# From the tenth group on, POOL issues a group of embedding gathers only after the preceding group has landed

**Profile.** How to read it: one execution, slowest core, us unless ns; L and a number is a source line. 1 busy time by engine, 2 the same in 40 slices (tenths; PEclk the granted TensorE clock), 3 DMA queues, 4 the chain that set the end, 5 groups by cost and what they waited for, 6 DMA issues and landing times.

```text
span 157.9 us, 2101 instructions
## 1 busy us (share of the span) xinstructions
PE 125.2 (79%) x773; PEld 105.7 (67%) x773; DVE 84.3 (53%) x162; ACT 78.1 (49%) x133; POOL 69.6 (44%) x69
## 2 busy tenths in 40 slices
PE   5999599999999999783018000999969999999994
PEld 5667277777777868582017000999869998988891
DVE  5699986989989998030010002574652631333431
ACT  3474977778999999310033002137353353335232
POOL 2388778778788887777777740000000000000000
PEclk9999969999999999999755555579999999999999
DMA  4757424555666215911211110000000000000000
GB/s 141 202 127 212 166 71 165 180 158 134 174 193 181 52 33 175 384 56 50 62 54 50 50 50 0 4 0 0 0 4 0 0 4 0 0 0 4 0 0 1
DMA packets 5049, 12.38 MB, mean 78 GB/s; under 512 B 1800, under 2 KB 2312, under 8 KB 4912
## 3 DMA queue, kind: packets, MB, share of 16 engines
q1 hardware_dynamic: 2954, 8.25, 16.4%
q0 software_dynamic: 1920, 3.94, 9.4%
q10 hardware_dynamic: 166, 0.08, 0.3%
HBM read 12.25 MB, written 0.00 MB: 78 GB/s over the span
## 4 chain that ended last, share of the span: by engine, by line
PE 66%; another core or an unknown queue 16%; DVE 6%; ACT 5%; DMA 3%; issue 2%; POOL 0%; SPq 0%; ACTq 0%; POOLq 0%; DVEq 0%
PE gram L441 17%; PE late L411 12%; PE late L412 12%; PE look L421 5%; PE gram L457 4%; DMA table<-in_tbl 3%; PE late L475 2%; PE late L476 2%; PE late L477 2%; PE gram L546 2%; DVE dots L605 2%; PE gram L550 2%; PE look L512 1%; ACT eT L628 1%
## 5 line engine op out<-in xcount | busy, mean ns | idle before, releaser
L354 POOL DMA_INDIRECT e_rows<-in_tbl,idx x60 | 68.7, 1145 | 22.7 <-issue 18.0
L441 PE MATMUL gram<-eT 128*123 128x104 f32 x256 | 33.4, 293 | 24.5 <-DVE dots L605 12.6
L441 PEld LDWEIGHTS gram<-eT 128*123 128x123 f32 x256 | 32.3, 209 | 25.5 <-issue 12.8
L411 PE MATMUL late<-onehot,table_hi 125*128 125x512 f32 x96 | 39.9, 416 | 2.5 <-ACT eT L628 1.6
L412 PE MATMUL late<-onehot,table_lo 125*128 125x512 f32 x96 | 38.2, 398 | 0.0
L775 DVE TENSOR_SCALAR onehot<-ids,row_of_partition 125x512 fp32r<-125x512 f32 x81 | 35.2, 488 | 3.8 <-PE late L412 2.1
L605 DVE COPY dots<-gram 32x208 f32<-32x208 f32 (+1 forms) x32 | 12.0, 376 | 45.5 <-remote 26.1
L628 ACT ACTIVATE dots<-gram 32x208 f32<-32x208 f32 x32 | 10.7, 334 | 44.6 <-remote 25.0
L411 PEld LDWEIGHTS late<-onehot,table_hi 125*128 125x128 f32 x96 | 18.5, 193 | 8.6 <-ACT eT L628 2.0
L412 PEld LDWEIGHTS late<-onehot,table_lo 125*128 125x128 f32 x96 | 18.6, 194 | 3.3
L628 ACT ACTIVATE table_hi<-table 125x1024 fp32r<-125x1024 f32 (+2 forms) x12 | 12.7, 1058 | 10.3 <-DMA table<-in_tbl 6.2
(11 more groups left out here) (61 smaller groups left out, 125.6 us busy)
## 6 DMA issues: line engine op xcount, KB each, us to landing
table<-in_tbl SPq DMA_DIRECT2D x6, 448.0 KB
table<-in_tbl SPq DMA_DIRECT2D x4, 560.0 KB
w_raw<-in_w SPq DMA_DIRECT2D x1, 1280.0 KB
e_rows<-in_tbl,idx POOLq DMA_INDIRECT x60
w_raw<-in_w SPq DMA_DIRECT2D x1, 512.0 KB
table<-in_tbl SPq DMA_DIRECT2D x2, 224.0 KB
table<-in_tbl SPq DMA_DIRECT2D x6, 52.0 KB
table<-in_tbl SPq DMA_DIRECT2D x4, 65.0 KB
```

The lines of the kernel that those rows point to most:

```text
L354: pool.indirect_dma_start(out=e_rows[:, t % 2, s, :], out_offset=None, in_=tables[f][:, :], in_offset=bass.IndirectOffsetOnAxis(ap=idx[:, ...
L411: pe.matmul(bank, table_hi[0:KP, i % 2, c, :], hot, start=c == 0, stop=False)
L441: last = pe.matmul(gram[0:ROWS_OUT, n % 2, q, 0:QUADS * NG_COL], eT_flat[:, b * SLOTS:b * SLOTS + ROWS_OUT], eT[:, b:b + QUADS, 0:NG_COL], ...
```

**Starting point.**

| what | value |
|---|---|
| time, median of 3 runs | 159.54 us (157.12 to 159.67) |
| profiled execution, its own time | 159.61 us |
| its span | 157.9 us |
| PE, PEld busy | 125.2, 105.7 us |
| DVE, ACT, POOL busy | 84.3, 78.1, 69.6 us |
| gathers | 60, mean 1145 ns on POOL, first and last start 6.4 and 92.1 us |

**Task.**

```python
e = jnp.stack([tbl_0[ids[:, 0]], ..., tbl_25[ids[:, 25]]], axis=1)          # (512, 26, 128)
combined = jnp.concatenate([dense[:, None, :], e], axis=1)                  # (512, 27, 128)
interactions = jnp.einsum('bfd,bgd->bfg', combined, combined)[:, iu, ju]    # pairs i < j
z = jnp.concatenate([dense, interactions], axis=1)
h = jnp.concatenate([z, dense], axis=1)
h = jnp.maximum(h @ W_top1 + b_top1, 0.0)
h = jnp.maximum(h @ W_top2 + b_top2, 0.0)
y = h @ W_top3
```

**Change tried.** Ahead of group k, from k = 9 on (counted from 0, in the order in which POOL issues them), POOL waits until group k - 1 has landed in full. Group 9 is the second group of tile 2. Nothing else changes: same gathers, same order, same buffers.

```diff
 OH_RING, IDS_RING, IDS_BANKS = 10, 3, 4
 IDS_AHEAD = 2
+PAUSED_FROM = 9
...
             for t, g in ALL_GROUPS:
                 if t >= 2:
                     wait_look_full(pool, ("group", t - 2, g))
+                k = ALL_GROUPS.index((t, g))
+                if k >= PAUSED_FROM:
+                    t1, g1 = ALL_GROUPS[k - 1]
+                    pool.wait_ge(rows_in[t1][g1], 16 * len(GROUPS[g1]))
                 for s in GROUPS[g]:
                     f = GATHERED[s]
                     pool.indirect_dma_start(
```

**After the run.** Change in run time: -11.7%.

The changed kernel takes 140.66 us (median of 4 runs, 138.96 to 141.06); the kernel before took 158.83 us beside it (157.12 to 159.67). The ratio is 0.883, 95% interval 0.877 to 0.889: faster by 11.7%. The ratio and its interval are those of the fast runs alone, without the changed kernel's run of 141.06 us; that of the two medians is 0.886. The profiled execution took 140.34 us with a span of 138.6 us.

What follows compares the result with a forecast made beforehand. The prediction took waits for held-back signals, not TensorE or the data rate, to bound the first two tiles. 159.5 - 25.8 = 133.7 us; with a little waiting left, 135 us, range 131 to 160.

Steps and rivals of the forecast that it cites:

- main step: Pair products of the first two tiles: POOL's uninterrupted gathers hold back finished-chunk signals; seven pauses let them through, gaining 25.8 us.
- the first two tiles shrink from 43.3 to 17.5 us: Pair products of the first two tiles: 7.02 us each plus an estimated 3.5 us for group transposes and weight splits.
- the pauses stay off the path: Last group's rows: they land near 103 us, before TensorE wants them near 106.8, so the pauses add no time.
- priced a pause at 1.3 us: POOL between gather groups: each pause costs 0.9 us and the time of a signal, an estimated 1.3 us.
- 0.4 us for a signal: POOL's pauses: the signal's share of the estimated 1.3 us per pause, beside 0.9 us for the landing.
- The rival that signals stay held until the gathers are over: First two tiles: despite pauses the second stretch ends about 9 us later; 169 us; slower had chance 0.14.
- The rival that each pause frees only some chunks: First two tiles: pauses release only part of the held chunks; near 147 us; no chance of its own given.

**Why the prediction was right in its main step, and where it missed.**

**The cause.** The main cause of the gain is that an unbroken stream of POOL's indirect gathers kept ScalarE and VectorE from learning that TensorE had finished a chunk of pair products, and that the pauses break this stream. The prediction took this from the trace of the kernel before, and runs bore it out. Without the gathers from the tenth group on the kernel took 130.0 us, and every chunk was counted within 0.02 us of the recorded end of its last matmul (counted: the trace records the update of the semaphore on which the copies wait); in the kernel before, the second, third and fourth chunk were counted 11.8, 25.4 and 11.8 us after it, in the changed kernel none more than some 2 us. With one pause at the tenth group and an unbroken stream after it the kernel took 159.6 us, as much as with none (159.7), and its chain again held 10.4 and 16.8 us without a producer. With the first pause left out and the six later ones kept it took 139.2 us. Gaps made by time alone, four fills of a scratch tile on POOL in the place of the wait, gave 144.7 us and no such wait, so POOL need not wait for the landing; but all gaps except the first outlasted it, so an idle gap and a gap with nothing under way are not told apart. POOL kept busy with fills in the place of the gathers took 129.5 us, the same bytes loaded by SP without a break 131.0 us: neither POOL's work nor the traffic holds anything back by itself. Of the six variants all but the one with a single pause ran once; the kernel before took 156.3 to 169.8 us in the runs beside them.

**How it shows in a trace.** These lines are TensorE's chunks and VectorE's copies in the kernel before (start, length, instructions, idle time before):

```profile
70.33 1.94 PE L441 MATMUL gram<-eT 128*123 128x104 f32 x16 [0.61 <-ACT dots L628]
...
81.53 0.77 DVE L605 COPY dots<-gram 32x208 f32<-32x208 f32 x2 [10.63 <-remote]
...
82.45 3.60 PE L441 MATMUL gram<-eT 128*123 128x104 f32 x16 [10.18 <-ACT dots L628]
...
97.73 1.56 DVE L605 COPY dots<-gram 32x208 f32<-32x208 f32 x4 [15.43 <-remote]
```

The matmuls of the third chunk start at 70.33 and are recorded as done by 72.27 us; the copies of the third and the fourth chunk run in one piece from 97.73. The page "Perfetto Trace Analysis" of the Trainium skill, section "Tensor Engine Instruction (MATMUL, LD_WEIGHTS)", says that a matmul's end in the profile is an estimate, and that its semaphore goes up once PSUM has acknowledged the write. In this trace the third chunk's recorded end and its count lie 25.4 us apart, where undisturbed chunks show 0.01 us. The matmuls themselves were not that late: the third and the fourth chunk were counted 0.16 us apart, at 97.70 and 97.86 us, while the 16 matmuls of a chunk take 1.70 us or more, so the fourth chunk's matmuls, and with them the third's ahead of them, had as good as run when the third was counted. Only TensorE's counts are seen to be late: ScalarE's and VectorE's copies ended at 82.2 and 82.3 us, amid the stream, and TensorE, which waited for them, started at 82.45. Nor does a load of instructions fall into the holds: from 72 to 98 us the DMA queues carried packets of the gathers alone.

**The size of the gain at its place.** The prediction had the first two tiles shrink from 43.3 to 17.5 us, by 25.8. They measured 17.2, by 26.1. This step was right.

**The step that failed: that the pauses stay off the path.** The prediction priced a pause at 1.3 us and had the last rows land near 103 us, before they are wanted at 106.8. A pause cost 1.95 us and more (2.25 us between two issues instead of 0.30), the first 5.2 us (5.46), as its rows landed while the weights came in; with that pause left out, the next one fell beside the weights and took 5.1 us. The last gather started at 108.5 instead of 92.1 us and its rows were in at 111.0. TensorE waited 4.4 us for them, and 2.6 us into this wait the granted clock fell from full to half, until 116.2 us. So the stage of the second layer grew from 4.7 to 10.3 us and the last tile's pair products from 7.1 to 8.4, together 6.9 us. The pause was priced by the moment at which a gather's last bytes are in, 2.1 us after its issue begins, and 0.4 us for a signal, a term that no run shows; in the changed kernel's page the landing is counted after 2.4 us, and the next gather began 3.2 us after the one it waited for (67.97 and 71.17 us), 0.8 us after that count. The pause beside the weight load had no price of its own. The page "DMA: Bandwidth & Descriptors" of the Trainium skill, section "Anatomy of one DMA — SWDGE (gpsimd) path", puts such a DMA at about 2.0 us fixed plus its bytes at 436 GB/s; for 64 KB that makes an estimated 2.15 us, and the trace's 2.4 us is 0.25 us longer.

**What else stood between 135 and 140.7 us.** The granted clock was 0.87 in the first layer, where it had been 1.00 in the kernel before, and this stage was 1.5 us longer; no run shows why the clock fell there, as TensorE was busy for 0.5 to 0.6 of each of the three microseconds ahead in both kernels. Against that, all that lies ahead of the pair products took 1.8 us less in the profiled execution. This lead was there before the change acts, when POOL issued the last gather ahead of the first pause (57.6 against 59.4 us), so it is luck. One copy still waited 3.2 us, to 104.8 us, while the four gathers of one group (99.0 to 103.7 us) were issued and landed, but TensorE had the second layer to do meanwhile. The rival that signals stay held until the gathers are over (169 us) was wrong: gaps of 2 to 3 us are enough. The rival that each pause frees only some chunks (147 us) lies as near to the measured time as the 135 us of the forecast; what decides against it is the 17.2 us of the first two tiles, not the total.

**What stays open.** No run shows what in the gathers holds TensorE's counts back, whether the last writes to PSUM or only the counts were late, whether plain transfers issued by POOL would do it too, nor what ended the first hold at 81.5 us while the stream still ran. During the one-hot products gathers also follow each other with 0.30 us between them, and no such wait is seen there; how that stage differs was not tried.

**What to carry to other kernels.**

Where engines wait for a producer that the profile can't name, and the recorded producer was done long before, look at what else runs through the whole stretch and take it away once: here leaving out the later gathers moved 159.7 to 130.0 us. A stream of indirect gathers that is off the critical path can still set the time, and a wait put into it can make the kernel faster. Price such a wait by the time from issue to the count that it waits for and from there to the next issue, times the number of waits, and check it against the moment at which the last data is wanted: 17 us of pauses moved the last rows from 94 to 111 us, and 4.4 us of that came back onto the path; the work behind it, in part at half the clock, took 2.5 us longer.

**What the runs showed of the hardware that was not expected.**

An unbroken run of POOL gathers, one every 1.25 us, went with waits of up to 16.8 us for a chunk that TensorE had finished by the records; groups of three or four with POOL idle for 2.25 us or more between them left waits without a named producer of 3.2 us at most. The same number of bytes in plain loads from SP, without a break for 31 us, left none. In the kernel before and with a single pause at the tenth group, the first hold ended at 81.5 and 79.8 us, in the middle of the stream, the second at 97.7 and 97.4 us, some 4.5 us after POOL's last gather had ended (93.05 and 93.1 us).
